# A transformer layer on one core: idle products around the first scores, and the place of a flag

## What was changed

The pairs of idle products ahead of batch 0's row units 13, 14 and 15 are left out, with the two waits in front of them (the wait for VectorE's maxima is repeated inside `row_scores`), and so are the pairs ahead of and behind the scores of step 1. VectorE writes the flag between the first and the second norm of unit 2, where it wrote it behind both.

```diff
@@ attention on VectorE
                 for g in range(NQUAD):
-                    if first and g == 3:
-                        dve.wait_ge(lost_all_summed, 1)
-                        nc.vector.tensor_scalar(FLAG[:], PS[0:1, 7, 0:1], 0.0, None, ALU.not_equal).then_inc(flag_set, 1)
                     s = QT * (g + 1) + LAG
...
                     first_norm(b, g, last and g == NQUAD - 1, s + 1 if beside else None)
+                    if first and g == 2:
+                        dve.wait_ge(lost_all_summed, 1)
+                        nc.vector.tensor_scalar(FLAG[:], PS[0:1, 7, 0:1], 0.0, None, ALU.not_equal).then_inc(flag_set, 1)
                     second_norm(b, g, s + 2 if beside and s + 2 < STEPS else None)
@@ the start on TensorE
             for unit in range(FIRST_UNITS):
                 if unit == FIRST_UNITS // 2:
                     pe.wait_ge(ident_in, 16)
-                if unit >= FIRST_UNITS - 3:
-                    pe.wait_ge(w_rounded, 1)
-                    after_units(pe, maxed, 0, 2 * (unit - 1), 2)
-                    keep_warm(START_BANKS[unit % 2], 2)
                 row_scores(0, unit, behind_turn=unit == FIRST_UNITS // 2 + 1, banks=START_BANKS)
                 if unit == FIRST_UNITS // 2:
                     turn_max(0, 0, FIRST_UNITS, START_BANKS[1])
             scores_T(0, 0)
             turn_max(0, 1, 2 * FIRST_UNITS, 6)
-            keep_warm(4, 2)
             for s in range(1, LAG):
                 scores_T(0, s)
-                keep_warm(4, 2)
```

## What the kernel has to compute

```python
# x: 8 batches of 512 tokens, width 256; 16 heads of 16; hidden width 1024
q, k, v = x @ Wq.T + bq, x @ Wk.T + bk, x @ Wv.T + bv       # split into heads
p = softmax(q @ k.T / sqrt(512))                            # over all keys
p = p * triu(ones(512, 512))                                # masked behind the softmax
y = layernorm(x + p @ v) * gamma + beta
x = layernorm(x + y)
h = silu(x @ W1.T * s1) * (x @ W2.T * s2)                   # ternary weights, scales per channel
h = gelu(h @ H1.T * s_h1)
h = gelu(h @ H2.T * s_h2)
x = layernorm(x + h @ W3.T * s3)
```

## The kernel as it stood

| | before |
|---|---|
| median of 3 runs | 1192.71 us (1192.52 to 1193.14) |
| the profiled execution's own time | 1191.62 us |
| its span in the trace | 1189.8 us |
| busy: PE / DVE / ACT / POOL | 97% / 66% / 41% / 34% |
| chain that ended last: PE / DVE / DMA / ACT | 92% / 4% / 2% / 1% |
| the span's mean granted TensorE clock | 0.978 of full speed |

### Its profile

One profiled execution on the slowest core, in us unless ns is written; L12 is line 12 of the kernel. 1 busy time (PEld: TensorE's weight loads), 2 busy tenths in 40 slices (PEclk: granted clock), 3 DMA queues, 4 the chain that ended last, 5 costly groups with the idle time before them and its releaser, 6 DMA issues.

```text
span 1189.8 us, 18400 instructions
## 1 busy us (share of the span) xinstructions
PE 1153.0 (97%) x7321; PEld 811.4 (68%) x7321; DVE 784.8 (66%) x1276; ACT 492.8 (41%) x660; POOL 402.9 (34%) x373
## 2 busy tenths in 40 slices
PE   6598999999999999999999999999999999999997
PEld 3254777667785677757777577866778577775886
DVE  5976774778737786377755777377873777648513
ACT  3465312762138511575116631276213851156311
POOL 1343423144222523226231442314422262222432
PEclk8579999999999999999999999999999999999999
DMA  8970332422224312333234133242222432232000
GB/s 294 346 208 30 122 93 64 108 87 91 73 55 109 142 55 56 89 75 142 72 91 104 58 112 86 55 108 96 83 73 55 109 142 71 52 64 69 1 1 18
DMA packets 44955, 111.71 MB, mean 94 GB/s; under 512 B 8001, under 2 KB 19649, under 8 KB 44865
## 3 DMA queue, kind: packets, MB, share of 16 engines
q1 hardware_dynamic: 40016, 98.01, 29.1%
q10 hardware_dynamic: 4848, 12.47, 3.0%
HBM read 88.95 MB, written 21.50 MB: 93 GB/s over the span
## 4 chain that ended last, share of the span: by engine, by line
PE 92%; DVE 4%; DMA 2%; ACT 1%; issue 1%; POOL 0%; SPq 0%; POOLq 0%; ACTq 0%
PE PS L1244 54%; PE PS L1156 11%; PE PS L1180 7%; PE PS L1120 6%; PE PS L1063 5%; PE PS L1187 3%; PE PS L1193 2%; PE PS L1080 2%; DVE neg_max L784 2%; DMA stacks<-qk_rows 1%; ACT probsT L678 1%; PE PS L1209 1%; PE PS L1128 1%; PE PS L1350 1%; DMA wq<-wqT_dram 0%
## 5 line engine op out<-in xcount | busy, mean ns | idle before, releaser
L777 DVE TENSOR_REDUCE neg_max<-PS 128x3 f32<-128x1536 f32 (+1 forms) x168 | 256.9, 1574 | 61.9 <-PE PS L1120 61.9
L540 POOL TENSOR_TENSOR hidA_lo<-hidA_full,hidA_hi 128x512 fp32r<-128x512 f32 x128 | 174.0, 1359 | 225.0 <-DVE hidA_hi L1024 180.5
L678 ACT ACTIVATE probsT<-PS 128x1024 f32<-128x1024 f32 x192 | 184.7, 1023 | 55.6 <-PE PS L1156 51.6
L1244 PE MATMUL PS<-hidA_hi,g 128*128 128x512 f32 x512 | 205.5, 401 | 0.4 <-POOL hidA_lo L540 0.4
L1244 PE MATMUL PS<-hidC_hi,g 128*128 128x512 f32 x512 | 203.0, 397 | 0.0
L1244 PE MATMUL PS<-hidA_lo,g 128*128 128x512 f32 x512 | 199.9, 390 | 0.0
L1244 PE MATMUL PS<-hidC_lo,g 128*128 128x512 f32 x512 | 199.7, 390 | 0.0
L540 POOL TENSOR_TENSOR hidC_lo<-hidC_full,hidC_hi 128x512 fp32r<-128x512 f32 x64 | 82.2, 1285 | 202.1 <-DVE hidC_hi L1024 202.1
L1156 PE MATMUL PS<-stacks 66*128 66x512 f32 x512 | 147.4, 418 | 0.5
L699 ACT ACTIVATE hidC_full<-PS,scales 128x512 f32<-128x512 f32 x64 | 44.2, 690 | 243.1 <-PE PS L1244 243.1
L699 ACT ACTIVATE hidA_full<-PS,scales 128x512 f32<-128x512 f32 x64 | 44.1, 689 | 218.6 <-PE PS L1244 218.6
(11 more groups left out here) (131 smaller groups left out, 1659.3 us busy)
## 6 DMA issues: line engine op xcount, KB each, us to landing
stacks<-qk_rows SPq DMA_DIRECT2D x124, 256.0 KB
stacks<-qk_rows SPq DMA_DIRECT2D x246, 128.0 KB
qk_rows<-qk_hi SPq DMA_DIRECT2D x16, 512.0 KB, 2.6
qk_rows<-qk_lo SPq DMA_DIRECT2D x16, 512.0 KB, 3.0
xT_sb<-xT_dram SPq DMA_DIRECT2D x8, 512.0 KB, 4.2
g_raw<-h1T_dram ACTq DMA_DIRECT2D x4, 1024.0 KB, 12.4
g_raw<-h2T_dram ACTq DMA_DIRECT2D x4, 1024.0 KB, 16.1
x_tok<-x_dram SPq DMA_DIRECT2D x8, 512.0 KB, 5.1
```

The costliest lines, as they stand in the source:

```text
L540: nc.gpsimd.tensor_tensor(lo[:, m, :], full[:, m, :], hi[:, m, :], ALU.subtract).then_inc(lo_done, 1)
L678: nc.scalar.activation(probs(s)[:, 2 * pair:2 * pair + 2, :], PS[:, bank:bank + 2, :], ACT.Exp, scale=SCALE).then_inc(exp_done, 1)
L777: ins = nc.vector.tensor_reduce(NEGM[:, half, at:at + hi - lo], PS[:, bank:bank + hi - lo, :], AX.X, ALU.max, negate=True)
L1244: ins = nc.tensor.matmul(out, d if swapped else w, w if swapped else d, start=(k == 0 and part == 0), stop=(k == kts - 1 and part == 1))
```

## Timing with the edit

Run time stayed within half a per cent, down by 0.36%.

| | before | after |
|---|---|---|
| median of 10 runs each | 1192.62 us (1189.67 to 1194.16) | 1187.63 us (1186.65 to 1190.51) |
| ratio after to before, 95% interval | | 0.9964 (0.9953 to 0.9975) |
| the profiled execution's own time | 1191.62 us | 1189.08 us |
| its span | 1189.8 us | 1187.2 us |
| its mean granted clock | 0.978 | 0.977 |

The ratio, which is taken over all the runs and not from the two medians (these are 5.0 us apart), makes the kernel 4.3 us faster (1192.7 x 0.0036; the interval says 3.0 to 5.6 us). The two profiled executions are only 2.5 us apart, and the reason is itself part of the answer: the trace after has a loss that other executions of the same kernel do not have.

What follows compares the result with a forecast made beforehand. The prediction took TensorE's chain of waits (92% of the span) as the bound: 1192.7 - 1.9 - 1.8 = 1189.0 us, or 1190.6 us with a later clock rise; weighed to 1189.6 us, between 1187.6 and 1191.8.

Steps and rivals of the forecast that it cites:

- The flag: In batch 0, the flag takes the second norm's place in unit 2; TensorE's next projection begins 1.8 us earlier.
- The idle products: In batch 0's opening, two pairs on the chain, 0.85 us each, and VectorE's 0.23 us gap: 1.9 us less.
- The clock's rise: In the opening, full speed, before at about 72 us, might come some 3 us later, giving back about 1.6 us.

## Looking back

### Why the prediction was right in direction and short in size

The forecast was 1189.6 us, 3.1 us less than before; the kernel took 1187.63 us, at the very lower end of the range given (1187.6 to 1191.8), and by the ratio it became 4.3 us faster (3.0 to 5.6). The main cause is the flag: moved by itself it took 3.3 us off (2.0 to 4.5), while leaving out the idle products by itself took 0.7 us off (from 1.9 less to 0.4 more), and the whole change once more 4.2 us.

**The flag, forecast 1.8 us.** The prediction said that the flag, written ahead of a norm and not behind it, would let the next projection start 1.8 us earlier. This is the term that was mis-sized. Its mechanism was right as far as it went: TensorE now stands 0.41 us where it stood 2.36 us, 1.95 us less on the chain of waits, and the second norm, which begins 0.12 us behind the flag's start, holds nobody up: the wait in front of the transposes that use its result was 1.36 us with the flag alone moved and 1.42 us before. The step that failed was to count only the length of the wait, and no change of the clock behind it. In three of the four traces with the flag late and its wait unfilled the granted clock fell to half within half a microsecond around the end of a wait of 2.35 to 2.40 us. There the stretch from the projection ahead of the wait to the transposes behind the branch took 9.1 to 9.6 us, against 8.30 us in the fourth, that of before, where the clock held, and 6.3 to 6.8 us with the flag early. Against the executions that lose the clock, the early flag is thus worth 2.3 to 3.3 us, not 1.9.

With the flag left late and six idle products put into the wait, the kernel became 1.7 us faster (0.4 to 3.0), though its projection started no sooner behind the flag, and in its trace the clock held. This supports the clock as the second price, but does not measure it: the trace also had full clock earlier, among the row units (the products for the maxima), ahead of what was changed. The mean granted clock of single executions points the same way. With the flag alone moved it was 0.9777 against 0.9762 for the kernel before beside it, about 3.5 us less at half clock of some 1190; with the wait filled 0.9780 against 0.9750, about 7 us less. The kernel before by itself differed by about 3 us between these two sets, so these means are rough. How the 3.3 us divide between the wait's 1.95 us and the clock is not settled.

The trace that the prediction read had no such fall. It was one execution, and a lucky one among this kernel's: its mean clock was 0.978, which 9 of 30 later executions reached.

**The idle products, forecast 1.9 us.** The prediction counted 0.23 us for a gap that the idle products ahead of the last row units left VectorE, and 2 x 0.85 us for the two pairs on the chain behind the turn, the transposing of the maxima. In the traces the opening, from VectorE's last 14 reductions to the end of the first products with v, went from 25.37 to 23.16 us, 2.2 us: 0.7 us for VectorE's gaps, of which the prediction counted one of two, and 1.5 us for the two pairs. (With the two pairs alone left out the kernel took 2.0 us less, 0.8 to 3.3.) The kernel as a whole got only 0.7 us from leaving all products out. One reason is seen in the traces: the pairs ahead of the row units were not pure loss. In two of the four traces that had them the clock was at full among the row units, from about 57 to 64 us, and the opening took 24.3 us, so that leaving all products out gains 1.1 us there and not 2.2; in none of the four traces without them was it so. With those three pairs alone left out the opening took 24.73 us, between the two cases, and the time did not move: 0.9999 (0.9988 to 1.0010). The late flag's wait took the clock in the trace without products, which hides 0.8 us of its gain against the trace before; but by their mean clock most executions of the kernel before lose it too (18 of 30 had 0.975 or less, where the three traces with that fall had 0.975 and 0.976), so this does not explain the small gain in the times. The rest of the shortfall is not explained and lies within the intervals.

**The clock's rise, feared 1.6 us later.** The prediction weighed a rise of the clock some 3 us later, once the idle products were gone, as a loss of 1.6 us. It did not happen. In all three traces with no idle product left in the opening the rise came at 69.8, 70.2 and 71.3 us, 0.2 to 0.9 us behind the end of the first products with v, against 72.0 us before. The fear took about 0.6 us off the forecast gain. The clock was at stake not here but 35 us later, at the flag.

**A loss that was not named.** In one of the two traces of the changed kernel the clock fell at the branch, around the end of a wait from 105.8 to 107.7 us, and 1.7 us were lost behind it; in the other, and with the flag alone moved, it held. The sum of the parts, 4.0 us, is about what the whole change measured, 4.2 and 4.3 us, so no large loss of this kind is left over in the times.

That the forecast came within 1.2 us of the 4.3 is partly luck: the flag brought 1.5 us more than its term, the fear for the clock's rise cost 0.6 us for nothing, and the idle products brought 1.2 us less than theirs.

The Trainium skill, on the page "TensorE: Matmul & The Clock Gate" (section "HAM oscillation — how this bites in real kernels"), describes a kernel in which the clock falls in waits of about 3 to 5 us for transfers between groups of matmuls, so that the next group starts slow. The traces here agree in kind, with 1.89 us for a projection behind the wait against 1.12 us, but show it for waits of 2.35 to 2.40 us already. Its section "What's actually happening" states that the point where the clock rises varies from run to run of the same kernel. The two traces of the whole change agree, with rises at 70.2 and 69.8 us.

### What to carry to other kernels

A wait of a busy TensorE can have two prices: its length on the chain (1.95 us of the flag's wait here) and what the clock takes behind it (0.8 to 1.3 us in three traces). So read the granted clock right behind each wait, and in more than one execution before calling a wait cheap. The second can be tried apart from the first by filling the wait with products that nobody reads: where that makes the kernel faster without moving anything, the clock is at stake; read the clock ahead of the edit as well, since it varied there too. Idle products that stand on the chain themselves cost about their length, here 1.5 us for two pairs of 0.85 us at half clock, so put them where the engine waits anyway.

### What the runs showed of the hardware that was not expected

The same wait, 2.35 to 2.40 us long, was followed by half clock in three traces and by full clock in one, and a wait of 1.91 us, at the branch, was followed by half clock in one trace, where waits of 1.36 to 1.42 us at the same place in four others were not. After such a fall the clock stayed at half (105.4 to 108.8 us with all products out, 107.7 to 111.1 us in the first trace of the whole change) although TensorE was at work throughout.

The rise in the opening came long after TensorE had become busy: in the kernel before, it worked without a pause from 63.65 us and had half clock until 72.0 us.

TensorE's standing at the branch was not a constant: 1.36 to 1.42 us when the products ahead of it ran at full clock (1.91 us in one trace), and 0.61, 0.62 and 1.16 us in the three traces where they ran at half clock. What else it waits for there was not tried.
